# A graph kernel: next graph's first pass on even steps and in pairs, and the value products after the scores

### What does this kernel compute?

```python
scores = jnp.einsum('hbnd,hbdm->hbnm', f_self, f_other)
masked = a_h * scores
masked = jnp.where(masked >= 0, masked, 0.2 * masked) / jnp.sqrt(jnp.float32(ATT))
masked = masked + jnp.where(a_h == 0, -1000000000.0, 0.0)
attn = jax.nn.softmax(masked, axis=-1) * jnp.where(a_h == 0, 0.0, 1.0)
node_features = relu(jnp.einsum('bhnm,bhmo->bhno', attn, feats) + bias)
x = layernorm(x + node_features)
# three times, with a relu after the first two:
H = A @ (H @ Wm.T) + H @ Ws.T + b
x = layernorm(x + H)
```

### Which lines change?

Pass A of the next graph has 176 units, not 150, in the convolutions: two at a time, every seventh slot from slot 36. Its other units go beside pass B in every even step. In all steps `values_b` now comes after `scores_b`; before, that was so only in the alone steps.

```diff
-AHEAD = 150
+AHEAD = 176
-A_FROM = LAYERS * GROUPS * SLOTS - 4 * AHEAD
+A_FROM = 36
+A_EVERY = 7
@@ def unit_a(b, s):
-    n = AHEAD + 5 * s // 8
-    return n if n <= LAST_A and 5 * (s + 1) // 8 > 5 * s // 8 else None
+    n = AHEAD + s // 2
+    return n if n <= LAST_A and s % 2 == 0 else None
@@ def build(...)
-        A_EVERY = 4
-        def unit_g(at):
+        def units_g(at):
             n, r = divmod(at - A_FROM, A_EVERY)
-            return n if r == 0 and 0 <= n < AHEAD else None
+            return (2 * n, 2 * n + 1) if r == 0 and 0 <= n < AHEAD // 2 else ()
@@ tensor: def step(b, s)
                 values = s % 2 == 1 and 0 <= s - 5 < ALL
-                if values and not alone(b, s):
-                    values_b(b, (s - 5) // 2)
...
                 if s < ALL:
                     scores_b(b, s)
-                if values and alone(b, s):
+                if values:
                     values_b(b, (s - 5) // 2)
@@ tensor, scalar: def between(b, l, j, s)   (vector: the same with before_relu, after_relu)
-                n = unit_g(at)
-                if b + 1 < B and n is not None:
-                    step_a(b + 1, n)
+                if b + 1 < B:
+                    for n in units_g(at):
+                        step_a(b + 1, n)
```

More of the change, by code:

```diff
@@ L901, in between @@
                     split_messages(b, l, GROUPS - 1)
[L902 to L905, removed]
+                if b + 1 < B:
+                    for n in units_g((l * GROUPS + j) * SLOTS + s):
+                        before_relu(b + 1, n)
+                        after_relu(b + 1, n)
                 if l == LAYERS - 1 and j >= 1 and s % 6 == 0 and s >= 12:
```

### What did one profiled run look like?

How to read it: one execution, slowest core, us unless ns; L and a number is a source line. 1 busy time by engine, 2 the same in 40 slices (tenths; PEclk the granted TensorE clock), 3 DMA queues, 4 the chain that set the end, 5 groups by cost and what they waited for, 6 DMA issues and landing times.

```text
span 7183.6 us, 97180 instructions
## 1 busy us (share of the span) xinstructions
PE 6581.9 (92%) x35760; PEld 2489.2 (35%) x35760; DVE 5990.0 (83%) x8789; ACT 2778.4 (39%) x5206; POOL 1950.4 (27%) x1879
## 2 busy tenths in 40 slices
PE   5999998999989999899999999999999999999999
PEld 1333333333333333333333333333333333333334
DVE  5999788887889878898789887889878998789981
ACT  0444404553045530555205552155511555125560
POOL 1333213332133321333113331133312333123320
PEclk9999999999999999999999999999999999999999
DMA  4433423334233342333323333333333333333310
GB/s 105 113 111 107 97 76 102 97 94 97 76 103 100 96 95 74 105 100 99 89 82 100 99 101 85 85 98 100 104 79 90 98 100 106 76 92 99 95 54 5
DMA packets 278007, 661.76 MB, mean 92 GB/s; under 512 B 90330, under 2 KB 129946, under 8 KB 277018
## 3 DMA queue, kind: packets, MB, share of 16 engines
q1 hardware_dynamic: 277530, 655.55, 34.0%
HBM read 630.81 MB, written 24.58 MB: 91 GB/s over the span
## 4 chain that ended last, share of the span: by engine, by line
PE 65%; DVE 22%; ACT 9%; issue 3%; DMA 1%; SPq 0%; ACTq 0%; POOL 0%; DVEq 0%; POOLq 0%
PE pB L653 17%; PE pO L545 12%; PE pB L521 11%; DVE pB L738 9%; PE pA L480 8%; ACT E L974 8%; DVE pA L698 7%; PE pB L533 7%; PE pB L480 4%; PE pB L657 1%; PE pO L578 1%; PE pA L533 1%; PE pA L521 1%; PE misc L462 1%; PE misc L489 1%
## 5 line engine op out<-in xcount | busy, mean ns | idle before, releaser
L974 ACT ACTIVATE E<-pB 125x500 f32<-125x500 f32 x4260 | 2266.0, 585 | 2057.4 <-PE pB L533 2057.2
L738 DVE SCALAR_TENSOR_TENSOR pB<-pB,MT 125x1000 f32<-125x1000 f32 x2130 | 2582.6, 1214 | 435.7 <-PE pB L521 431.8
L698 DVE CUSTOM_DVE_ANT_0 pA<-pA,M 125x1000 f32<-125x1000 f32 x1749 | 2101.3, 1201 | 201.7 <-PE pA L480 193.9
L521 PE MATMUL pB<-FS,FO 96*125 96x500 bf16 x4260 | 1546.1, 410 | 298.6 <-ACT E L974 211.3
L653 PE MATMUL pB<-AT,M3S 125*64 125x500 fp8e4 x10368 | 1332.4, 381 | 38.0 <-DVE M3S L889 37.9
L533 PE MATMUL pB<-FQ,FO 98*125 98x500 bf16 x4260 | 1285.4, 383 | 51.6 <-DVE pB L738 48.1
L1103 POOL TENSOR_SCALAR M<-A 125x1000 bf16<-125x1000 f32 x576 | 592.6, 1029 | 2620.4 <-DVE cm L698 1641.7
L545 PE MATMUL pO<-E,VA 125*17 125x500 f32 x9216 | 1202.8, 594 | 4.0 <-ACT E L974 4.0
L480 PE MATMUL pA<-FO,FS 96*125 96x500 bf16 x3498 | 1097.4, 395 | 85.6 <-DVE cm L698 81.7
L1113 POOL TENSOR_SCALAR MT<-AT 125x1000 bf16<-125x1000 f32 x576 | 592.5, 1029 | 2144.2 <-issue 2052.2
L521 PEld LDWEIGHTS pB<-FS,FO 96*125 96x125 bf16 x4260 | 511.9, 135 | 1702.3 <-ACT E L974 1612.0
(11 more groups left out here) (84 smaller groups left out, 2322.3 us busy)
## 6 DMA issues: line engine op xcount, KB each, us to landing
A<-in_adj SPq DMA_DIRECT2D x576, 437.5 KB
AT<-in_adj_turned SPq DMA_DIRECT2D x576, 437.5 KB
A<-in_adj SPq DMA_DIRECT2D x576, 50.8 KB
AT<-in_adj_turned SPq DMA_DIRECT2D x576, 50.8 KB
scratch<-M3S SPq DMA_DIRECT2D x48, 375.0 KB, 4.2
FS<-scratch SPq DMA_DIRECT2D x288, 62.5 KB, 3.0
FO<-scratch SPq DMA_DIRECT2D x48, 375.0 KB, 12.7
E<-in_x_turned SPq DMA_DIRECT2D x8, 750.0 KB, 23.5
```

The source lines that it names most:

```text
L521: last = mm(bank_b(b, s)[0:P, a, 0:C], FO[0:KS, h, P * (i % T):P * (i % T) + P], FS[0:KS, h, C * (s // UNITS):C * (s // UNITS) + C], start ...
L698: v.tensor_tensor_reduce(pu, pu, banks(M16[:, p % 3, :]), 1.0, NEG, ALU.add, ALU.max, cm[:, p // NJ % 2, h, p % NJ:p % NJ + 1]).then_inc(m ...
L738: v.scalar_tensor_tensor(out=pu, in0=pu, scalar=0.0, op0=ALU.max, in1=MT[:, e % RING, s // PAIRS % 2, :].unsqueeze(1).broadcast_to([P, 2, C]),
L974: nc.scalar.activation(E[0:P, s % 4, C * a:C * a + C], bank_b(b, s)[0:P, a, 0:C], ACT.Exp, scale=0.2).then_inc(exp_done, 1)
```

### What were the times without the change?

| What | Before |
|---|---|
| time, median of 3 runs | 7183.4 us (7175.86 to 7188.35) |
| profiled execution: own time, span | 7185.41 us, 7183.6 us |
| TensorE matmul busy | 6581.9 us, 92% |
| VectorE busy | 5990.0 us, 83% |
| ScalarE busy | 2778.4 us, 39% |
| GpSimd busy | 1950.4 us, 27% |
| chain that ended last | PE 65%, DVE 22%, ACT 9% |

### Did it help?

The edit cost 8.5% of the run time.

The changed kernel takes 7805.34 us (median of 4 runs, 7747.5 to 7818.45) beside 7184.42 us before: the ratio is 1.085, with a 95% interval from 1.0795 to 1.0906. It is slower, by 621 us.

The account below looks back on a forecast made before the run. Mixed steps were taken as paced by the loop from exponent matmul to Exp to next scores, the convolution as bound by TensorE. 48 us a graph plus 5 for waits, 371 us over seven graphs, gave 7550 us, range 7400 to 7660.

Parts of the forecast that it names:

- an odd step would grow by the whole of the values: Mixed steps, graphs 1 to 7: values behind the scores fill no wait, so an odd step becomes 1.86 + 0.97 = 2.83 us.
- forecast from counts: Mixed steps before the change: about 94 Exps in 100 us, two a step, give 2.13 us a step, 4.26 a pair.
- The loss per graph: Mixed steps, graphs 1 to 7: 112 pairs lose 0.43 us each, 48 us a graph, although 26 units have left.
- 88 pairs in the convolution equal 150 single units within 3 us: Convolution, bound by TensorE: a pair should cost about 1.0 us, a single unit 0.57, so both patterns take nearly equal time.
- 5 us of waits: Convolution: 5 us added for some waits for VectorE.
- TensorE's clock stays as it was: Whole kernel: the prediction has no term for the clock and does not mention it.
- graph 0 changes little: Graph 0, which has a pass-A unit in every step: little change, with no size given.
- The strongest way to the other side: Mixed steps: values hide in a wait for pass B's VectorE operation, pair 3.8 us, then about 6870 us; faster 0.08.

### Why the forecast had the right side and too small a size

**The cause.** The values stand behind the scores. In a mixed step TensorE runs, for pass B of one graph, an exponent matmul and the scores of a later step, in every odd step the values, and in some steps a pass-A unit of the next graph. It runs its matmuls in order, and the scores of a step wait for the Exp of the bank whose exponent was issued only at the start of that step. Ahead of the scores the values filled that wait; behind them they are added to it, and a pair of steps takes 4.81 us instead of 4.24. With the order put back alone, the changed kernel took 6915.4 us instead of 7805.3; with the new order alone, the kernel before took 7591.9 us instead of 7180.5 (as measured beside it), that is +411 us. The Trainium skill says the same of the queue ("TensorE: Matmul & The Clock Gate", Part 3, The mechanism): matmuls stay in strict order, and only weight loads are pulled ahead. This trace agrees: TensorE sat idle for 0.53 us of an odd step waiting for Exp, while values whose Exps had been done for steps stood next behind.

**Why the other parts gave nothing.** The rest of the change, even-step pass A and 26 units moved to the convolutions, is worth much with the old order: a pair of steps falls from 4.24 to 3.81 us with it, and that kernel is 265 us faster than the one before (6915.4 beside 7180.5). The two were not run apart. With the values behind, the pair takes 4.81 us with either pattern: the pass-A unit of an even step lies in the wait for Exp anyway (with the order alone, such steps took 1.16 us from exponent to scores with a unit and without), and TensorE's own chain of exponent, wait, scores and values sets the pace. So moving 26 units to the convolution saved nothing in the mixed steps and still cost 92 us in the convolutions.

**Point by point.**

- That an odd step would grow by the whole of the values: right. It measured 2.91 us where 2.83 was forecast, an even one 1.90 for 1.86. The pair came to 4.81 us, 0.12 more than the sum of rows taken from other steps. Of this 0.09 lies ahead of the values, which start 0.36 us after the second scores, where the exponent had followed after 0.26; the rest lies in the exponent behind the values, whose two matmuls start 0.26 us apart there and 0.22 elsewhere. Before the change the pair was 4.24 us (forecast from counts: 4.26). The loss per graph is 59 us, forecast 48; over seven graphs 412 us, forecast 336.
- That 88 pairs in the convolution equal 150 single units within 3 us, with 5 us in all: mis-sized. The convolution grew by 12 to 14 us a graph, 92 us in seven (forecast 35). A pair takes about 1.0 us of TensorE when it flows, as forecast, with its slots 2.59 us; but where VectorE isn't done with the bank of the second unit, which was so in every other pair of the rows shown, the period is 2.84 us. Over the seven convolutions a pair took 1.15 us of TensorE on average, 0.57 a unit, which is what a single unit had taken; with its 5 us of waits the forecast came to 1.06 a pair. TensorE's weight loads for the second bank waited 190 us for VectorE's maximum in the whole trace, 54 us before (us in total, times, longest; the kernel after first):

```profile
PEld pB L480 <- DVE cm L696: 190.3, 330, 1.0
PEld pB L480 <- DVE cm L698: 54.0, 86, 0.9
```

- That TensorE's clock stays as it was: the forecast put this at nothing, without a word on it, and this is the step of the sum that failed. In four of seven graphs the clock stayed at half (granted 0.50, 1.2 GHz) for 133 to 140 us at the start of the mixed steps. There a pair took 6.80 us, and those stages measured 576 to 579 us instead of 542: 142 us in all, more than half of the 262 us by which the forecast fell short of this execution.
- That graph 0 changes little: right, +8 us in its mixed stage (a pair 4.81 us, 4.63 before).
- The strongest way to the other side, values hidden in a wait for pass B's VectorE operation and 3.8 us a pair: with the values put back ahead of the scores the pair did take 3.81 us. But the wait that hid them was the one for Exp, ahead of the scores, and the change had moved the values out of it.

Together: 412 + 92 + 142 + 8 - 21 (two alone steps fewer in each graph) = 633 us, the difference of the two spans; 371 were forecast (336 + 35 + nothing for the rest). The range ended at 7660 us. The kernel with the order alone lies inside it (7591.9 us); the longer convolutions and the clock, which stayed low for long only in the combination, carried the time past it.

### What carries over to other kernels?

On an engine that runs in order, ask of each piece which wait it lies in, not only how long it is: with 0.62 us cut off the values, a pair of steps fell by 0.04 us where they stood ahead of the wait and by 0.63 where they stood behind it. Two changes that touch the same wait are not to be added: the order cost 411 us by itself and 890 us beside the rest of the change, which gained 265 us with the old order and nothing in the mixed steps with the new one. The clock can change with a change of order, too: it cost 142 us here, and neither part by itself had a stretch of half clock longer than 17 us. A forecast needs a term or a wider range for that.

### What did the runs show of the hardware that was not expected?

The granted clock fell at the start of a graph's mixed steps in the kernel before too, for about 10 us. In the changed kernel it came back after about 14 us in three graphs, and in four it did not. The stretch behind graph 0's convolution, and what stood ahead of it:

```profile
1130.60:1270.50 139.90, 131.90 (x367) 42.58 (x366) 77.83 (x99) 47.59 (x87) 31.87 (x30) 0.50 0.28 77
1115.00:1130.60 15.60, 12.45 (x79) 5.43 (x78) 14.06 (x30) 2.74 (x4) 5.09 (x5) 1.00 0.26 69
```

During the 139.9 us TensorE's matmuls took longer but filled 132 us, and the clock came back without a change in the work. Just before the fall TensorE had waited 1.81 us for VectorE. The same wait stands ahead of the short stretch of graph 2; here are the matmuls that ended it in graphs 1 and 2:

```profile
1130.37 0.93 PE L533 MATMUL pB<-FQ,FO 98*125 98x500 bf16 x2 [1.81 <-DVE pB L736]
...
2121.55 0.61 PE L533 MATMUL pB<-FQ,FO 98*125 98x500 bf16 x2 [1.81 <-DVE pB L736]
```

In the four graphs of this execution with a long stretch the clock fell within 0.2 us of the end of this wait; in the three with a short one it fell 2.2 to 2.4 us after it. In a run that multiplied one head of values instead of four it was alike: two stretches of 177 us fell within 0.1 us of the end, four of 48 us and one of 14 us fell 2.6 to 3.1 us after it. The run of the changed kernel with the highest mean clock (0.972) was the fastest, 7747.5 us; that with the lowest (0.956) the slowest, 7818.45.

Why the moment of the fall should decide between 14 and 140 us stays open. It isn't that moment alone: with the values put back ahead of the scores, falls within 0.2 us of the end of the same wait lasted 10 to 14 us. It isn't the 4.81 us pair by itself either: the kernel with the order alone had the same pair, with pass A in 5 of 8 steps, and no such stretch. Less work for TensorE did not help either: with the values cut to a quarter of the columns behind the scores, the clock also fell amid steady steps, after no wait longer than 0.53 us in the 15 us ahead of one such fall, and that kernel took 8057 us, more than with all the columns. With the same short values ahead of the scores the mean clock was 0.955, beside 0.988 with all columns there, at about the same time (6916.5 and 6915.4 us).

And four heads of values took no longer than one: eight records in 1.03 us, two in 1.01.
